# Two attention blocks of a decoder kernel: the projected result is added to the residual by VectorE straight from its PSUM bank

## The chip, the cores and the metric

The kernel runs on one core of one Trainium2 chip. The core has TensorE (matrix products), VectorE, ScalarE, GpSimd and the DMA queues that SyncE issues. The metric is the device time of one execution in microseconds (us), as the median of several runs. The profile comes from one more execution, whose own time stands beside its span below.

## What is computed

The input x is 32 sequences of 128 tokens with 128 features, the context 32 sequences of 77 tokens with 128 features. Six blocks follow one another, each added to the residual x: a recurrent time mix with its own feed-forward part, cross attention to the context with a causal mask, a mixture of experts, a state-space block, a second cross attention without mask, and a quantised feed-forward block.

```python
x = x + _L0_attn_ref(_layernorm(x), ...)                   # time mix
x = x + _L0_xattn_ref(_layernorm(x), ctx_1024, ctx_1024, ...)   # attention, layer 0
x = x + _L0_ffn_ref(_layernorm(x), ...)                    # experts
x = x + _L1_attn_ref(_layernorm(x), ...)                   # state space
x = x + _L1_xattn_ref(_layernorm(x), ctx_1024, ctx_1024, ...)   # attention, layer 1
x = x + _L1_ffn_ref(_layernorm(x), ...)                    # quantised feed-forward
```

Each attention has 16 heads of 8 features: queries from the normalised x, keys and values from the context, softmax over the 77 keys, and an output projection with bias. The changed code is the last step of an attention, in which its projected result is added to x, and the statistics of x (for the layernorm of the next block) that are taken behind it.

## The kernel before, in words

Everything is written by hand: each engine has a program of its own, and the engines are tied together by semaphores that count finished steps. Nothing reorders them: an engine takes its instructions in the order of its program, and a wait holds back all that stands behind it.

`attention_block` is called twice, for layer 0 and layer 1. A first part makes normalised x, queries and keys and adds the projection's bias to x. The second part, with which this case is concerned, goes through the 32 batches, one batch per slot, in four turns of eight. The helper `skewed` writes out each engine's order: it gets a list of stages with a lag for each, and in slot n it calls the stages in the order of the list, each for batch n plus its lag. Turns 1 and 2 are a hardware loop; turns 0 and 3 are written out plainly. For a batch n the work is:

- GpSimd, `masked` (L974, L976, L980): the keys and values of the batch, masked by head.
- TensorE, `score` (L1151 adds the causal mask, in layer 0 only; L1155): the scores of 16 heads in banks 0 to 3. It waits until VectorE has finished with the scores of the batch before.
- VectorE, `first`: maximum over the keys (L1024), then the subtraction of the maximum (L1027), both reading the scores from PSUM.
- ScalarE, `exponential` (L1085): the probabilities, not yet divided by their sum.
- TensorE, `turns` (L1162): three sets of transposes of the probabilities into banks 4 and 5; ScalarE, `copies` (L1104): three copies of these to SBUF.
- TensorE, `weights` with `weigh` (L1178), called the weighing below: the product with the values in columns 0 to 127 of bank 6 (even batches) or 7 (odd), and the sums of the probabilities in columns 128 to 255.
- ScalarE, `inverses` (L1090, L1092): one over the sums; VectorE, `weighed` (L1034): the product of the two, to SBUF.
- TensorE, `project` (L1191): the output projection, in columns 256 to 383 of the same bank.
- ScalarE, `outputs` (L1097): a copy of it to the SBUF tile y (one of two); GpSimd, `add` (L993): x plus y; VectorE, `stats` (L329): statistics of x.

The orders in one slot n before the change, with the batch of each stage:

| engine | order within slot n |
|---|---|
| TensorE | score n+1, transposes 0 and 1 of n, project n-2, transposes 2 of n, weighing n |
| VectorE | weighed n-2, statistics n-5, maximum and subtraction n+1 |
| ScalarE | inverses n-1, copy 0 of n, output copy n-2, copies 1 and 2 of n, exponential n+1 |
| GpSimd | masked n, addition n-3 |

The weighing of batch n writes the bank in which the projected result of batch n-2 lies, so it waits for whoever takes that result out:

```python
def weights(it, n):
    pe.wait_ge(g.sem, g.done(it, f"vm{n}"))
    pe.wait_ge(ay.sem, n_of(ay, it, "y", n - 2))
    weigh(it, n, 0, vm[:, n % 2])
    weigh(it, n, T, v_mask).then_inc(ef.sem, 1)
```

Here `ay` counts ScalarE's output copies, `gx` GpSimd's additions, `eo` TensorE's projections, and `n_of` gives the count that is reached once the named step of that batch is done.

Of the kernel before, what the change touches and what calls it, by code (L numbers as in the profile page):

```python
# [9 lines left out]
ACT = mybir.ActivationFunctionType  # L10
ALU = mybir.AluOpType
AX = mybir.AxisListType

B, T, C = 32, 128, 128
# [59 lines left out]
class Memory:  # L74
# [52 lines left out]
    def bank(self, i):  # L127
        return self.ps[:, i * W:(i + 1) * W]
# [718 lines left out]
def attention_block(nc, mem, ctx, layer, v_mask_in, tokens, split):  # L847
# [7 lines left out]
    def steps(name, names, ahead=1):  # L855

        if layer == 0:
            mem.attention_sems[name] = sem(name)
        turns = layer * (NIT + ahead) * len(names.split())
        return Steps(mem.attention_sems[name], names, ahead, turns)  # L860
# [27 lines left out]
    inv = mem.take(2, T)  # L888
    oT, y = (xl[:, rest + i * 2 * T:rest + (i + 1) * 2 * T].rearrange("p (q t) -> p q t", q=2) for i in range(2))
    bias = mem.take(C)  # L890
# [25 lines left out]
    eo = steps("pe_project", " ".join(f"out{n}" for n in range(NB)))  # L916
    ay = steps("act_out_copy", " ".join(f"y{n}" for n in range(NB)))
    gx = steps("pool_add", " ".join(f"x{n}" for n in range(NB)))
    g = steps("pool", " ".join(f"hi{n} km{n} vm{n}" for n in range(NB)))
# [11 lines left out]
    def batch(it, n):  # L931
        return bass.ds(it * NB + n, 1)

    with nc.Block() as block:
# [18 lines left out]
        def _(pool):  # L953
            pool.sem_inc(g.sem, g.credit())
            pool.sem_inc(gl.sem, gl.credit())
            pool.sem_inc(gx.sem, gx.credit())

# [30 lines left out]

            def add(it, n, final=False):
                x = mem.x[:, batch(it, n), :].rearrange("p a c -> p (a c)")  # L990
                pool.wait_ge(ay.sem, ay.done(it, f"y{n}"))
                pool.wait_ge(gb.sem, gb.done(it, "bias"))
                pool.tensor_tensor(x, x, y[:, n % 2], ALU.add).then_inc(gx.sem, 1)  # L993

            skewed(pool, NIT, NB, (0, masked), ("turn", lambda it: query_lows(it, 0)), (-3, add))

        @block.vector
        def _(dve):
            for s in (d, dm):
                dve.sem_inc(s.sem, s.credit())  # L1000
# [29 lines left out]
            def weighed(it, n, final=False):  # L1030
# [3 lines left out]
                dve.tensor_tensor(oT[:, n % 2], bank(6 + n % 2)[:, 0:T], inv[:, n % 2], ALU.mult).then_inc(dm.sem, 1)  # L1034

            def stats(it, n, final=False):
                dve.wait_ge(gx.sem, gx.done(it, f"x{n}"))
                take_stats(dve, mem, it, n)

            mem.stats_taken = True  # L1040
            skewed(dve, NIT, NB, (-2, weighed), (-5, stats), (1, first))

        @block.scalar
        def _(act):
            for s in (norm.act, aq, ah, a, af, ab, ay) + ((context.act,) if context else ()):
                act.sem_inc(s.sem, s.credit())
# [46 lines left out]

            def outputs(it, n, final=False):
                act.wait_ge(eo.sem, eo.done(it, f"out{n}"))
                act.wait_ge(gx.sem, n_of(gx, it, "x", n - 2))
                act.activation(y[:, n % 2], bank(6 + n % 2)[:, 2 * T:2 * T + C], ACT.Copy).then_inc(ay.sem, 1)  # L1097

            def copies(parts):
# [6 lines left out]

            skewed(act, NIT, NB, ("half_turn", lambda it: query_highs(it, 0)), (0, second_highs), (-1, inverses), (0, copies((0,))), (-2, outputs), (0, copies((1,))), (0, copies((2,))), (1, exponential))

        @block.tensor
        def _(pe):  # L1110
# [71 lines left out]
            def weights(it, n):  # L1182
                pe.wait_ge(g.sem, g.done(it, f"vm{n}"))
                pe.wait_ge(ay.sem, n_of(ay, it, "y", n - 2))
                weigh(it, n, 0, vm[:, n % 2])
                weigh(it, n, T, v_mask).then_inc(ef.sem, 1)
# [1197 lines left out]
```

## Time and profile before

| | us |
|---|---|
| median of 3 runs | 1233.73 |
| lowest, highest | 1232.64, 1234.37 |
| the profiled execution, its own time | 1233.32 |
| its span in the trace | 1231.5 |
| first maximum to last maximum, attention layer 0 | 245.76 to 403.90 |
| first maximum to last maximum, attention layer 1 | 896.66 to 1036.67 |

The two attention loops are thus some 158 and 140 us of the span. A view "in order of time" has a row for each instruction or merged run of like ones: its start and duration in us, the engine, the line of the kernel, the operation, what it writes and reads, how many, and in brackets the idle time of the engine just before it with the engine and line whose end released it. PE is a TensorE matmul, PEld a TensorE weight load, DVE is VectorE, ACT ScalarE, POOL GpSimd.

### The profile page before, as it was taken

To read this page: it belongs to the slowest core of one execution; us is meant where nothing else is said; L and a number is where in the kernel's file an instruction comes from. 1 tells how busy PE (TensorE), PEld (TensorE's weight loads), DVE (VectorE), ACT (ScalarE), POOL (GpSimd) and SP (SyncE) were. 2 spreads that over 40 slices of the span, in tenths; PEclk is the share of its full clock that TensorE was granted. 3 is DMA by queue.
4 is the path that set the end of the run, shared out by engine and by line. 5 is a ranking of instruction groups with operands and counts; after the bars stand their busy time and mean duration, and the time that the engine had idled before them with its cause. 6 is when DMAs were issued, how large, how long until landed. Compare 5 with 4: busy or idle time off the path is not lost. (4 is left out here: it accounts for less than half of the span.)

```text
span 1231.5 us, 24331 instructions
## 1 busy us (share of the span) xinstructions
PE 871.4 (71%) x7376; PEld 608.6 (49%) x7376; DVE 852.5 (69%) x1668; ACT 730.6 (59%) x1257; POOL 408.8 (33%) x456
## 2 busy tenths in 40 slices
PE   2873997589999772099999066678579998394007
PEld 1442676366666662078887033346256776142007
DVE  4999775256666570089998478877877776666994
ACT  3974643567777422088887058734468887277774
POOL 0000002346655167528888200000566665000000
PEclk9985898889999757599999579559879999597558
DMA  8900001101110013245552400000101010000002
GB/s 316 385 30 0 1 0 38 52 23 38 28 37 6 18 62 94 78 132 162 165 162 91 158 1 1 0 0 1 48 22 44 22 42 3 0 0 1 0 0 68
DMA packets 60303, 71.64 MB, mean 58 GB/s; under 512 B 6081, under 2 KB 39297, under 8 KB 60098
## 3 DMA queue, kind: packets, MB, share of 16 engines
q1 hardware_dynamic: 55088, 59.96, 15.9%
q0 software_dynamic: 4992, 10.36, 2.4%
q8 instruction: 39, 0.64, 0.2%
q10 hardware_dynamic: 146, 0.36, 0.1%
q14 instruction: 38, 0.31, 0.1%
HBM read 30.55 MB, written 30.02 MB: 49 GB/s over the span
## 5 line engine op out<-in xcount | busy, mean ns | idle before, releaser
L1024 DVE TENSOR_REDUCE attention<-psum 128x16 f32<-128x1232 f32 x64 | 92.3, 1442 | 101.0 <-PE psum L1155 100.9
L1398 POOL DMA_INDIRECT sorted_y<-experts x92 | 117.2, 1274 | 56.9 <-DVE experts L1528 29.1
L1104 ACT ACTIVATE attention<-psum 128x512 f32<-128x512 f32 x192 | 111.0, 595 | 36.6 <-PE psum L1162 36.1
L1162 PE MATMUL psum<-pack,attention 128*128 128x128 f32 x768 | 113.8, 285 | 6.6 <-ACT attention L1104 1.6
L958 POOL MEMSET attention<- 128x3072 f32 x2 | 5.3, 2660 | 338.6 <-POOLq L480 186.9
L1178 PE MATMUL psum<-attention 128*32 128x128 f32 x3072 | 112.3, 279 | 6.5
L1085 ACT ACTIVATE attention<-attention 128x1232 f32<-128x1232 f32 x64 | 78.9, 1232 | 45.1 <-DVE attention L1027 45.0
L1162 PEld LDWEIGHTS psum<-pack,attention 128*128 128x128 f32 x768 | 83.9, 143 | 30.5 <-issue 16.4
L1027 DVE TENSOR_TENSOR attention<-psum,attention 128x1232 f32<-128x1232 f32 x64 | 92.2, 1441 | 2.9
L1178 PEld LDWEIGHTS psum<-attention 128*32 128x32 f32 x3072 | 74.3, 109 | 38.4 <-ACT attention L1104 24.4
L980 POOL TENSOR_TENSOR attention<-attention 128x384 f32<-128x384 f32 x64 | 64.9, 1014 | 38.2 <-PE psum L1178 38.2
L1688 PE MATMUL psum<-experts_split 128*128 128x512 f32 x184 | 75.2, 409 | 1.0 <-DVE experts_split L1551 0.4
L1392 POOL DMA_INDIRECT sorted_h<-experts x64 | 61.6, 962 | 39.2 <-DVE experts L1465 20.0
L1690 PE MATMUL psum<-experts_split 128*128 128x512 f32 x184 | 72.7, 395 | 0.0
L1689 PE MATMUL psum<-experts_split 128*128 128x512 f32 x184 | 72.5, 394 | 0.0
L2089 PE MATMUL psum<-pack,ffn 128*1 128x128 f32 x5 | 1.8, 352 | 87.5 <-DVE ffn L2074 87.5
L993 POOL TENSOR_TENSOR x_res<-x_res,x_norm 128x128 f32<-128x128 f32 (+1 forms) x64 | 29.3, 458 | 91.7 <-ACT x_norm L1097 91.7
L1633 ACT ACTIVATE experts<-psum,experts 128x512 f32<-128x512 f32 x92 | 56.3, 700 | 2.3 <-PE psum L1690 2.3
L1155 PE MATMUL psum<-scores_split 32*128 32x308 f32 x768 | 46.3, 344 | 12.0 <-POOL scores_split L976 6.5
L239 ACT ACTIVATE rs<-rs 128x32 f32<-128x32 f32 x10 | 2.3, 229 | 81.6 <-DVE rs L208 71.9
L1696 PE MATMUL psum<-pack,experts 128*128 128x128 f32 x92 | 14.8, 286 | 49.0 <-DMA experts<-sorted_h 49.0
L2265 PE MATMUL psum<-ffn 128*128 128x512 f32 x96 | 45.5, 625 | 0.8 <-ACT ffn L2192 0.8
(321 smaller groups left out, 2299.3 us busy)
## 6 DMA issues: line engine op xcount, KB each, us to landing
sorted_h<-time_mix SPq DMA_DIRECT2D x65, 264.0 KB, 3.9
experts<-sorted_h SPq DMA_DIRECT2D x23, 264.0 KB, 3.2
experts<-in_w_moe SPq DMA_DIRECT2D x23, 260.0 KB, 2.7
experts<-in_w_moe SPq DMA_DIRECT2D x23, 256.0 KB, 3.0
attention<-attention SPq DMA_DIRECT2D x16, 154.0 KB
attention<-kv SPq DMA_DIRECT2D x16, 154.0 KB
pack<-in_pack SPq DMA_DIRECT2D x1, 2364.5 KB, 13.3
x_norm<-sorted_y SPq DMA_DIRECT2D x4, 512.0 KB, 5.4
```

The costliest lines, as they stand in the source:

```text
L980: pool.tensor_tensor(vm[:, n % 2], v_rows[:, p, b], v_mask, ALU.mult).then_inc(g.sem, 1)
L1024: dve.tensor_reduce(by_group(mx[:, n % 2].unsqueeze(2))[:, :, :, 0], scores, AX.X, ALU.max).then_inc(d.sem, 1)
L1027: dve.tensor_tensor(by_group(shifted[:, n % 2]), scores, by_group(mx[:, n % 2].unsqueeze(2).broadcast_to([128, H, S])), ALU.subtract).then ...
L1085: act.activation(prob[:, n % 2, 0:4 * GS], shifted[:, n % 2].rearrange("p h s -> p (h s)"), ACT.Exp, scale=ATT_SCALE).then_inc(a.sem, 1)
L1104: act.activation(pT[:, k], bank(4 + (NK * n + k) % 2), ACT.Copy).then_inc(af.sem, 1)
L1162: last = pe.transpose(bank(4 + (NK * n + k) % 2)[:, grp * T:(grp + 1) * T], prob[:, n % 2, grp * GS + 128 * k:grp * GS + 128 * k + 128], m ...
L1178: last = pe.matmul(bank(6 + n % 2)[rows, at:at + T], lhs[:, k, rows], pT[:, k, grp * T:(grp + 1) * T], start=(k == 0), stop=(k == NK - 1))
L1392: pool.indirect_dma_start(sorted_h, bass.IndirectOffsetOnAxis(slots[:, k, b:b + 1], 0), h_rows[:, b, :], None).then_inc(scattered, 16)
L1398: pool.indirect_dma_start(sorted_y, bass.IndirectOffsetOnAxis(dest[:, n, j:j + 1], 0), y_rows[:, p, j, :], None).then_inc(stored[p], 16)
L1688: pe.matmul(out, w_hi, x_lo, start=start, stop=False)
L1689: pe.matmul(out, w_lo, x_hi, start=False, stop=False)
L1690: return pe.matmul(out, w_hi, x_hi, start=False, stop=stop)
```

## The change

VectorE gets a stage `add` that waits for the projection, reads the result from bank 6 or 7 and adds it to x. ScalarE's stage `outputs`, GpSimd's stage `add` and the tile y are gone. The statistics stand at lag -3 rather than -5, and wait for VectorE's own addition. The weighing waits for that addition in place of ScalarE's copy; the new semaphore is `dr`. In VectorE's list of stages the addition, at lag -2, stands last, behind `first`.

```diff
-            def add(it, n, final=False):
-                x = mem.x[:, batch(it, n), :].rearrange("p a c -> p (a c)")
-                pool.wait_ge(ay.sem, ay.done(it, f"y{n}"))
-                pool.wait_ge(gb.sem, gb.done(it, "bias"))
-                pool.tensor_tensor(x, x, y[:, n % 2], ALU.add).then_inc(gx.sem, 1)
-
-            skewed(pool, NIT, NB, (0, masked), ("turn", lambda it: query_lows(it, 0)), (-3, add))
+            skewed(pool, NIT, NB, (0, masked), ("turn", lambda it: query_lows(it, 0)))
...
+            def add(it, n, final=False):
+                x = mem.x[:, batch(it, n), :].rearrange("p a c -> p (a c)")
+                dve.wait_ge(eo.sem, eo.done(it, f"out{n}"))
+                dve.wait_ge(gb.sem, gb.done(it, "bias"))
+                dve.tensor_tensor(x, x, bank(6 + n % 2)[:, 2 * T:2 * T + C], ALU.add).then_inc(dr.sem, 1)
+
             def stats(it, n, final=False):
-                dve.wait_ge(gx.sem, gx.done(it, f"x{n}"))
+                dve.wait_ge(dr.sem, dr.done(it, f"x{n}"))
                 take_stats(dve, mem, it, n)
 
             mem.stats_taken = True
-            skewed(dve, NIT, NB, (-2, weighed), (-5, stats), (1, first))
+            skewed(dve, NIT, NB, (-2, weighed), (-3, stats), (1, first), (-2, add))
...
-            def outputs(it, n, final=False):
-                act.wait_ge(eo.sem, eo.done(it, f"out{n}"))
-                act.wait_ge(gx.sem, n_of(gx, it, "x", n - 2))
-                act.activation(y[:, n % 2], bank(6 + n % 2)[:, 2 * T:2 * T + C], ACT.Copy).then_inc(ay.sem, 1)
-
...
-            skewed(act, NIT, NB, ("half_turn", lambda it: query_highs(it, 0)), (0, second_highs), (-1, inverses), (0, copies((0,))), (-2, outputs), (0, copies((1,))), (0, copies((2,))), (1, exponential))
+            skewed(act, NIT, NB, ("half_turn", lambda it: query_highs(it, 0)), (0, second_highs), (-1, inverses), (0, copies((0,))), (0, copies((1,))), (0, copies((2,))), (1, exponential))
...
             def weights(it, n):
                 pe.wait_ge(g.sem, g.done(it, f"vm{n}"))
-                pe.wait_ge(ay.sem, n_of(ay, it, "y", n - 2))
+                pe.wait_ge(dr.sem, n_of(dr, it, "x", n - 2))
```

VectorE's instructions in slots 3 and 4 of layer 0, before. TENSOR_REDUCE is the maximum, the 128x1232 one the subtraction, L1034 `weighed`.

```order
L1034 TENSOR_TENSOR x_norm<-psum,attention 128x128 [waits at0_pe_project,at0_act_inv,at0_pe_out]
L1024 TENSOR_REDUCE attention<-psum 128x16 [waits at0_dve_scores,at0_pe_scores]
L1027 TENSOR_TENSOR attention<-psum,attention 128x1232 [waits at0_act_exp,at0_dve_scores]
L1034 TENSOR_TENSOR x_norm<-psum,attention 128x128 [waits at0_pe_project,at0_act_inv,at0_pe_out]
L1024 TENSOR_REDUCE attention<-psum 128x16 [waits at0_dve_scores,at0_pe_scores]
L1027 TENSOR_TENSOR attention<-psum,attention 128x1232 [waits at0_act_exp,at0_dve_scores]
```

The same engine and slots now. L1032 is the addition, L1026 `weighed`, L1016 and L1019 are maximum and subtraction.

```order
L1026 TENSOR_TENSOR x_norm<-psum,attention 128x128 [waits at0_pe_project,at0_act_inv,at0_pe_out]
L329 BN_STATS bn<-x_res 128x6 [waits at0_dve_add]
L1016 TENSOR_REDUCE attention<-psum 128x16 [waits at0_dve_scores,at0_pe_scores]
L1019 TENSOR_TENSOR attention<-psum,attention 128x1232 [waits at0_act_exp,at0_dve_scores]
L1032 TENSOR_TENSOR x_res<-x_res,psum 128x128 [waits at0_pool_bias,at0_pe_project]
L1026 TENSOR_TENSOR x_norm<-psum,attention 128x128 [waits at0_pe_project,at0_act_inv,at0_pe_out]
L329 BN_STATS bn<-x_res 128x6 [waits at0_dve_add]
L1016 TENSOR_REDUCE attention<-psum 128x16 [waits at0_dve_scores,at0_pe_scores]
```

The addition stands directly behind the subtraction of the slot, and the statistics come two slots earlier than before.

TensorE's instructions of layer 0 from the scores of a batch to the first weighing, before:

```order
L1151 MATMUL psum<-attention 128x308 [waits at0_pool_split,at0_dve_scores,at0_pool]
L1151 MATMUL psum<-attention 128x308 x3
L1155 MATMUL psum<-scores_split 128x308 x12
L1162 MATMUL psum<-pack,attention 128x128 [waits at0_act_out,at0_act_exp]
L1162 MATMUL psum<-pack,attention 128x128 x3
L1162 MATMUL psum<-pack,attention 128x128 [waits at0_act_out]
L1162 MATMUL psum<-pack,attention 128x128 x3
L1191 MATMUL psum<-pack,x_norm 128x128 [waits at0_dve_out]
L1162 MATMUL psum<-pack,attention 128x128 [waits at0_act_out,at0_act_exp]
L1162 MATMUL psum<-pack,attention 128x128 x3
L1178 MATMUL psum<-attention 32x128 [waits at0_act_out,at0_act_out_copy,at0_pool]
```

And now (all lines are 7 lower):

```order
L1148 MATMUL psum<-scores_split 128x308 x12
L1155 MATMUL psum<-pack,attention 128x128 [waits at0_act_out,at0_act_exp]
L1155 MATMUL psum<-pack,attention 128x128 x3
L1155 MATMUL psum<-pack,attention 128x128 [waits at0_act_out]
L1155 MATMUL psum<-pack,attention 128x128 x3
L1184 MATMUL psum<-pack,x_norm 128x128 [waits at0_dve_out]
L1155 MATMUL psum<-pack,attention 128x128 [waits at0_act_out,at0_act_exp]
L1155 MATMUL psum<-pack,attention 128x128 x3
L1171 MATMUL psum<-attention 32x128 [waits at0_act_out,at0_dve_add,at0_pool]
```

Nothing moved on TensorE. Its first weighing matmul waits for VectorE's addition (`at0_dve_add`) where it waited for ScalarE's copy (`at0_act_out_copy`).

## Rows read from the trace of the kernel before

**Rows 1.** The page's part on busy time: engine, us, share, instructions.
```profile
PE 871.4 (71%) x7376; PEld 608.6 (49%) x7376; DVE 852.5 (69%) x1668; ACT 730.6 (59%) x1257; POOL 408.8 (33%) x456
```

**Rows 2.** Busy time by stretch, in us, with the granted clock behind the engines.
```profile
265.00:410.00 145.00, 138.58 (x2222) 98.58 (x2214) 92.15 (x114) 107.03 (x208) 84.66 (x118) 1.00 0.10 27
920.00:1040.00 120.00, 113.50 (x1980) 84.44 (x1982) 88.53 (x108) 98.75 (x195) 80.93 (x112) 1.00 0.11 28
770.00:810.00 40.00, 28.20 (x70) 15.94 (x70) 35.78 (x62) 26.50 (x55) 0.00 (x0) 0.50 0.00 0
```

**Rows 3.** In order of time: a plain slot of attention layer 0, n = 2.
```profile
261.92 1.44 DVE L1024 TENSOR_REDUCE attention<-psum 128x16 f32<-128x1232 f32 x1 [1.91 <-PE psum L1155]
...
263.14 0.28 ACT L1097 ACTIVATE x_norm<-psum 128x128 f32<-128x128 f32 x1
...
263.32 1.17 ACT L1104 ACTIVATE attention<-psum 128x512 f32<-128x512 f32 x2
263.39 1.44 DVE L1027 TENSOR_TENSOR attention<-psum,attention 128x1232 f32<-128x1232 f32 x1
263.50 0.46 POOL L993 TENSOR_TENSOR x_res<-x_res,x_norm 128x128 f32<-128x128 f32 x1 [1.72 <-ACT x_norm L1097]
263.79 0.38 PEld L1178 LDWEIGHTS psum<-attention 128*32 128x32 f32 x16 [0.17 <-issue]
...
264.54 0.81 PEld L1178 LDWEIGHTS psum<-attention 128*32 128x32 f32 x32 [0.38 <-ACT attention L1104]
...
264.75 0.28 DVE L1034 TENSOR_TENSOR x_norm<-psum,attention 128x128 f32<-128x128 f32 x1
...
265.56 0.70 PE L1151 MATMUL psum<-attention 128*128 128x308 bf16 x4
...
266.18 0.69 PE L1155 MATMUL psum<-scores_split 32*128 32x308 f32 x12
...
266.93 1.44 DVE L1024 TENSOR_REDUCE attention<-psum 128x16 f32<-128x1232 f32 x1 [1.90 <-PE psum L1155]
```

**Rows 4.** TensorE, the weighing of batch 1, in a slot without output copy.
```profile
258.77 1.84 PE L1178 MATMUL psum<-attention 128*32 128x128 f32 x48
```

**Rows 5.** Waits in attention layer 0: us in total, times, longest.
```profile
PEld psum L1178 <- ACT attention L1104: 11.6, 33, 0.4
```

**Rows 6.** In order of time: a looped slot of layer 0, weighing to next maximum.
```profile
345.18 0.40 PEld L1178 LDWEIGHTS psum<-attention 128*32 128x32 f32 x16 [0.17 <-issue]
...
348.61 1.44 DVE L1024 TENSOR_REDUCE attention<-psum 128x16 f32<-128x1232 f32 x1 [1.84 <-PE psum L1155]
```

**Rows 7.** The same stretch in layer 1, a looped slot and a plain one.
```profile
1003.09 0.40 PEld L1178 LDWEIGHTS psum<-attention 128*32 128x32 f32 x16 [0.17 <-issue]
...
1005.82 1.44 DVE L1024 TENSOR_REDUCE attention<-psum 128x16 f32<-128x1232 f32 x1 [1.14 <-PE psum L1155]
...
1034.16 0.38 PEld L1178 LDWEIGHTS psum<-attention 128*32 128x32 f32 x16 [0.17 <-issue]
...
1036.67 1.44 DVE L1024 TENSOR_REDUCE attention<-psum 128x16 f32<-128x1232 f32 x1 [1.07 <-PE psum L1155]
```

**Rows 8.** In order of time: the end of attention layer 1.
```profile
1045.52 0.29 DVE L1034 TENSOR_TENSOR x_norm<-psum,attention 128x128 f32<-128x128 f32 x1 [3.57 <-ACT attention L1092]
...
1045.86 0.30 PEld L1191 LDWEIGHTS psum<-pack,x_norm 128*128 128x128 f32 x2 [0.89 <-DVE x_norm L1034]
...
1046.39 0.28 ACT L1097 ACTIVATE x_norm<-psum 128x128 f32<-128x128 f32 x1 [0.79 <-PE psum L1191]
...
1047.23 0.29 DVE L329 BATCH_NORM_STATS2 bn<-x_res 128x6 f32<-128x128 f32 x1 [0.77 <-POOL x_res L993]
```

**Rows 9.** VectorE: batch 31's maximum in layer 0, batch 3's in layer 1.
```profile
403.90 1.44 DVE L1024 TENSOR_REDUCE attention<-psum 128x16 f32<-128x1232 f32 x1 [1.71 <-PE psum L1155]
...
911.18 1.44 DVE L1024 TENSOR_REDUCE attention<-psum 128x16 f32<-128x1232 f32 x1 [1.27 <-PE psum L1155]
```

**Rows 10.** TensorE: scores at the start of layer 0, at the low clock.
```profile
249.89 1.14 PE L1155 MATMUL psum<-scores_split 32*128 32x308 f32 x12
```

More of the change, by code:

```diff
@@ L888, in attention_block @@
     inv = mem.take(2, T)
-    oT, y = (xl[:, rest + i * 2 * T:rest + (i + 1) * 2 * T].rearrange("p (q t) -> p q t", q=2) for i in range(2))
+    oT = xl[:, rest:rest + 2 * T].rearrange("p (q t) -> p q t", q=2)
     bias = mem.take(C)
@@ L916, in attention_block @@
     eo = steps("pe_project", " ".join(f"out{n}" for n in range(NB)))
-    ay = steps("act_out_copy", " ".join(f"y{n}" for n in range(NB)))
-    gx = steps("pool_add", " ".join(f"x{n}" for n in range(NB)))
+    dr = steps("dve_add", " ".join(f"x{n}" for n in range(NB)))
     g = steps("pool", " ".join(f"hi{n} km{n} vm{n}" for n in range(NB)))
@@ L955, in _ @@
             pool.sem_inc(gl.sem, gl.credit())
-            pool.sem_inc(gx.sem, gx.credit())
             pool.memset(v_rows[:, :, :, :, :], 0.0).then_inc(cleared, 1)
@@ L987, in query_lows @@
                 pool.tensor_tensor(q_lo[:, p], chunk(q32, it, p), q_hi[:, p].bitcast(F32), ALU.subtract).then_inc(gl.sem, 1)
-            def add(it, n, final=False):
-                x = mem.x[:, batch(it, n), :].rearrange("p a c -> p (a c)")
-                pool.wait_ge(ay.sem, ay.done(it, f"y{n}"))
-                pool.wait_ge(gb.sem, gb.done(it, "bias"))
-                pool.tensor_tensor(x, x, y[:, n % 2], ALU.add).then_inc(gx.sem, 1)
-            skewed(pool, NIT, NB, (0, masked), ("turn", lambda it: query_lows(it, 0)), (-3, add))
+            skewed(pool, NIT, NB, (0, masked), ("turn", lambda it: query_lows(it, 0)))
         @block.vector
         def _(dve):
-            for s in (d, dm):
+            for s in (d, dm, dr):
                 dve.sem_inc(s.sem, s.credit())
@@ L1034, in weighed @@
                 dve.tensor_tensor(oT[:, n % 2], bank(6 + n % 2)[:, 0:T], inv[:, n % 2], ALU.mult).then_inc(dm.sem, 1)
+            def add(it, n, final=False):
[3 more added lines that the diff above has]
+                dve.tensor_tensor(x, x, bank(6 + n % 2)[:, 2 * T:2 * T + C], ALU.add).then_inc(dr.sem, 1)
             def stats(it, n, final=False):
-                dve.wait_ge(gx.sem, gx.done(it, f"x{n}"))
+                dve.wait_ge(dr.sem, dr.done(it, f"x{n}"))
                 take_stats(dve, mem, it, n)
             mem.stats_taken = True
-            skewed(dve, NIT, NB, (-2, weighed), (-5, stats), (1, first))
+            skewed(dve, NIT, NB, (-2, weighed), (-3, stats), (1, first), (-2, add))
         @block.scalar
         def _(act):
-            for s in (norm.act, aq, ah, a, af, ab, ay) + ((context.act,) if context else ()):
+            for s in (norm.act, aq, ah, a, af, ab) + ((context.act,) if context else ()):
                 act.sem_inc(s.sem, s.credit())
```

## The prediction

> **What bounds the kernel now.** I read the page's first part first [rows 1]: TensorE is the busiest engine with 71% of the span and VectorE follows with 69%, but that is a mean over six blocks with different limits. The change touches the two attention blocks alone, so I went to the busy time by stretch [rows 2]. In the steady part of the first attention TensorE is busy for 138.58 of 145 us, in the second for 113.50 of 120 us, both at a granted clock of 1.00, while VectorE has 92.15 and 88.53 us. There TensorE sets the pace and every other engine has room. VectorE looks like the natural place for one more short operation. A busy share doesn't say when the work is wanted, though, and for that I read one slot in order of time [rows 3].
>
> I call r the start of the maximum of batch n+1, which opens slot n on VectorE. In rows 3 r is 261.92. The maximum takes 1.44 us, the subtraction starts at r+1.47 and takes 1.44, so it ends at r+2.91. The next operation starts under its tail, at r+2.83. Beside it TensorE projects batch n-2, ScalarE copies the result at 263.14 (0.28 us), and TensorE begins the weighing of batch n at 263.79, that is r+1.87, 1.04 us before the subtraction ends. It runs 16 weight loads, stands still for 0.38 us for the last ScalarE copy of the probabilities, runs 32 more, scores batch n+2, and the next maximum starts at 266.93. The slot is 5.01 us long. The important thing in these rows is that weighing and subtraction run side by side.
>
> **What is removed.** ScalarE's copy, 0.28 us in each of 64 batches. It stands between the first copy of the probabilities and the other two. Does it hold anything up? The weighing of batch 1, whose slot has no such copy yet, started at 258.77, and the next two came after it at the same pace: 263.79 is 5.02 us later, and the next maximum 5.01 us after the last [rows 3, 4]. The last copy of the probabilities waits for TensorE's third set of transposes anyway. Ends for this term are 0 and the gap that the copy opens: 263.32 less 263.14 is 0.18 us a slot. I take 0, since neighbouring slots with and without it are equally long. GpSimd's addition goes too. Nothing but the statistics waits for it, and GpSimd had idled 1.72 us before it [rows 3], so I cost that at 0; what hides it is TensorE's 5.01 us.
>
> **What is added on VectorE.** One addition of 128x128 from a PSUM bank and SBUF. The nearest row has the same form, a product of PSUM and SBUF of that size: 0.28 us [rows 3]. Sixty-four of them are 18 us of VectorE's time, which its 1.9 us of idle before each maximum would hide if only VectorE's load counted. The statistics keep their price and come two slots earlier, where the result is already there.
>
> **The wait that comes with it.** The weighing of batch n writes the bank from which batch n-2's projected result must first be taken. Before, ScalarE took it at 263.14 to 263.42, ahead of the weighing at 263.79. After the change VectorE takes it, and the order on that engine is maximum n+1, subtraction n+1, then the addition of n-2. The engine works through its list in order, so the addition can't use the gap before the maximum. It starts at r+2.83 and ends at r+3.11. From the end of a VectorE result to TensorE's first weight load that waits for it the trace shows 0.05 us: 1045.52 plus 0.29 against 1045.86 [rows 8]. So the weighing starts at r+3.16, not r+1.87. Queued behind it on TensorE stand the scores of batch n+2, and for those the next maximum waits. That closes a circle: maximum, subtraction, addition, weighing, scores, maximum. Nothing in it overlaps any more.
>
> One thing is given back. By r+3.16 the last copy of the probabilities has long ended (263.32 plus 1.17 is r+2.57), so the pause of 0.38 us within the weighing goes. It stands 33 times with 11.6 us in the first attention [rows 5]. I take off 0.38 us in the plain slots and 0.36 in the looped ones, where 11.6/33 is 0.35.
>
> **Length of a slot after the change.** It is 3.16 us up to the start of weighing, plus the stretch from there to the next maximum, less the pause:
> - first attention, plain slots: 266.93-263.79 = 3.14, less 0.38 = 2.76; slot 5.92 us [rows 3]
> - first attention, slots inside the hardware loop: 348.61-345.18 = 3.43, less 0.36 = 3.07; slot 6.23 us [rows 6]
> - second attention, plain (its scores have no mask matmuls): 1036.67-1034.16 = 2.51, less 0.38 = 2.13; slot 5.29 us [rows 7]
> - second attention, looped: 1005.82-1003.09 = 2.73, less 0.36 = 2.37; slot 5.53 us [rows 7]
>
> **How many slots.** The weighings of batches 0 and 1 wait for no earlier addition. Those of batches 2 to 29 lie between the maxima of batches 3 and 31: 28 intervals. The loop holds turns 1 and 2, 16 slots, and 12 are plain. Before, these 28 took 403.90-261.92 = 141.98 us in the first attention and 1036.67-911.18 = 125.49 in the second [rows 3, 7, 9]. After, 16x6.23+12x5.92 = 170.7 and 16x5.53+12x5.29 = 152.0. That is +28.7 and +26.5 us.
>
> **Ends of the blocks.** The weighing of batch 30 is delayed too, but the transposes behind it waited for the exponential anyway, so I put +0.3 us on each block. At the very end copy, GpSimd's addition and the statistics run one after the other, 1046.39 to 47.23 before the statistics start [rows 8]. Now the addition takes 0.28 and the statistics follow at once: -0.5 us on each block. Together -0.4.
>
> **Sum.** 28.7+26.5-0.4 = +54.8 us. The profiled execution took 1233.32 us, with a span of 1231.5, and the median of the runs shown is 1233.73. So 1233.3+54.8 = 1288.
>
> **Rivals.**
> *The wait costs nothing, and the kernel is not slower.* The mechanism is in the slot itself: if TensorE reached the weighing only at r+3.16 or later, the addition would be in time. That is the deciding point. It reaches it at r+1.87 here, so it would need 1.3 us more work between scores and weighing, or VectorE would have to start its maximum that much earlier, which it can't, as it waits for the scores. If it held, at best the 0.18 us behind ScalarE's copy came back in 56 slots, 10 us, with 1 us at the ends: 1222; with nothing coming back, 1233. For it speaks only VectorE's idle time. That the edit doesn't move the addition is excluded by the order of the instructions. Faster 3%, no change 3%.
>
> *The pause stays.* If weight loads after the 16th are slow for a reason other than ScalarE's copy, 0.37 us stay in each of 56 slots: +21 us, 1309. The trace names ScalarE as releaser in all 33 places, which speaks against it. Smaller losses belong here too, such as an issue gap like the 0.17 us at 263.79 [rows 3] behind the new wait inside the loops, 32x0.17 = 5 us. 13%.
>
> *TensorE loses its clock.* After the change its work of under 5 us is spread over 5.3 to 6.2 us, with a gap of 1.5 us before each weighing. The trace has a stretch in the state-space block where TensorE is busy 28.20 of 40 us and the granted clock is 0.50, its lower level of 1.2 GHz [rows 2]; the row doesn't tell whether the clock fell there or before. At the low clock the scores took 1.14 us in place of 0.69 [rows 3, 10]. With the same ratio of 1.65 on the mask matmuls (0.70 us) and on the weighing (1.2 us of loads) a slot grows by 0.45+0.45+0.8 = 1.7 us in the first attention and 1.25 in the second, 28x2.95 = +83 us, 1371; 1330 if the low clock holds half of the time. Against it: the gap is short, and batches follow evenly. The Trainium skill speaks for this rival: its page "TensorE: Matmul & The Clock Gate", section "A second HAM failure mode: psum-queue depth-cycling", tells of a kernel whose short idles between groups of matmuls made the clock swing between its two levels. In both steady stretches of rows 2 the clock is 1.00 throughout, though pauses of 0.2 to 0.4 us recur there; no row shows a recurring gap of 1.5 us. 7%.
>
> **How the numbers follow.** The sum as worked out, within 10 us either way (1278 to 1298), 74%; the pause stays 13%; clock 7%; not slower 6%. For the range I take the sum with a gain of 0.18 us in each slot below (1278, and a little more in case semaphore and issue gaps shrink too: 1272), and the first slower rival above, 1312. That leaves out the clock and the two cases without a loss, some 15%. A measurement of this kernel can tell about 0.2% from no change. Faster by more than that 3%, within it 3%, slower 94%.
>
> **What would show it.** In the profile after: maxima 5.9 and 6.2 us apart in the first attention, 5.3 and 5.5 in the second; a new wait of weighing for VectorE's addition, near 1.5 us and some 58 times, 85 to 90 us in all; TensorE's pause for ScalarE within the weighing gone; the idle time before the maximum longer, not shorter, in spite of VectorE's extra work; the clock at 1.00. ScalarE's busy time falls by 18 us, GpSimd's by 29, VectorE's rises by 18. The prediction is wrong if the maxima stay 5.0 us apart, or if the weighing starts before the subtraction's end.

## The result and the profile after

| | before | after |
|---|---|---|
| median, us | 1233.18 (4 runs) | 1288.23 (4 runs, 1287.29 to 1289.85) |
| ratio | | 1.0448, 95% interval 1.0431 to 1.0464 |
| span of the profiled execution | 1231.5 | 1286.9 |
| 28 intervals of maxima, attention layer 0 | 141.98 | 170.85 |
| the same, layer 1 | 125.49 | 153.19 |

The change costs 55 us. The two rows of intervals hold 28.9 and 27.7 of it, 56.6 together; the rest of the span gave back 1.2. The span grew by 55.4.

The kernel after, its page, busy time (answers to [rows 1]):

```profile
PE 860.5 (67%) x7376; PEld 614.4 (48%) x7376; DVE 868.9 (68%) x1732; ACT 723.5 (56%) x1193; POOL 379.2 (29%) x392
```

VectorE has 16.4 us more work than before and TensorE 10.9 less; no engine is busier than TensorE was before (871.4 us), and the kernel is 4.5% slower. So the loss is waiting. Busy time by stretch, with the granted clock behind the five engines (answers to [rows 2]):

```profile
265.00:430.00 165.00, 126.15 (x2106) 96.80 (x2106) 95.63 (x136) 97.82 (x169) 70.17 (x87) 1.00 0.09 23
940.00:1095.00 155.00, 114.39 (x2082) 92.54 (x2080) 100.69 (x142) 102.72 (x177) 72.56 (x90) 1.00 0.10 26
```

TensorE falls from 138.58 of 145 us to 126.15 of 165, and its clock stays at 1.00. In order of time, the plain slot that stands in [rows 3], after the change; r is 262.51:

```profile
262.51 1.44 DVE L1016 TENSOR_REDUCE attention<-psum 128x16 f32<-128x1232 f32 x1 [1.90 <-PE psum L1148]
...
263.33 0.38 PE L1184 MATMUL psum<-pack,x_norm 128*128 128x128 f32 x2
...
263.98 1.44 DVE L1019 TENSOR_TENSOR attention<-psum,attention 128x1232 f32<-128x1232 f32 x1
264.50 0.60 ACT L1097 ACTIVATE attention<-psum 128x512 f32<-128x512 f32 x1 [0.32 <-PE psum L1155]
265.34 0.28 DVE L1032 TENSOR_TENSOR x_res<-x_res,psum 128x128 f32<-128x128 f32 x1
...
265.69 1.28 PEld L1171 LDWEIGHTS psum<-attention 128*32 128x32 f32 x48 [1.47 <-issue]
...
267.17 0.38 PEld L1144 LDWEIGHTS psum<-attention 128*128 128x128 bf16 x4 [0.20 <-issue]
...
268.55 1.44 DVE L1016 TENSOR_REDUCE attention<-psum 128x16 f32<-128x1232 f32 x1 [2.53 <-PE psum L1148]
```

The projected result lies ready at 263.71 (L1184), and VectorE takes it at 265.34, when the subtraction is nearly through. The addition ends at 265.62, and TensorE's first weight load of the weighing follows at 265.69, r+3.18, where it was r+1.87. All 48 loads then run without the pause. The chain is serial: maximum, subtraction, addition, weighing, scores, next maximum at r+6.04. VectorE idles for 2.53 us before that maximum, more than the 1.90 us before the change, though it has more to do.

The name behind the 1.47 us deserves a look. The view of waits doesn't speak of VectorE at all (stretch 265 to 430 us):

```profile
PEld psum L1171 <- issue: 33.0, 21, 1.7
PE psum L1171 <- issue: 31.6, 23, 1.5
```

The first weighing matmul waits for three semaphores, and the profile couldn't put the wait down to one of them; in other slots it names GpSimd's keys, which had long been made. A reader who went by the releaser's name would look in the wrong place. The neighbouring rows in time show it: the weight loads start 0.06 to 0.07 us after the addition's end, in 58 of 58 slots with this wait, whatever name stands in brackets.

### The profile page after: what moved, and what is told of

Its sections match the earlier page's. It is cut to its first block and busy times, and to the rows that moved or that the text cites. A ratio compares the mean times of both kernels' runs of the same rounds, so it can differ in the third digit from the quotient of the medians.

```text
span 1286.9 us, 24231 instructions
## 1 busy us (share of the span) xinstructions
PE 860.5 (67%) x7376; PEld 614.4 (48%) x7376; DVE 868.9 (68%) x1732; ACT 723.5 (56%) x1193; POOL 379.2 (29%) x392
## 5 line engine op out<-in xcount | busy, mean ns | idle before, releaser
L1016 DVE TENSOR_REDUCE attention<-psum 128x16 f32<-128x1232 f32 x64 | 92.3, 1442 | 140.8 <-PE psum L1148 140.8
L1171 PE MATMUL psum<-attention 128*32 128x128 f32 x3072 | 98.8, 275 | 79.5 <-issue 65.2
L1097 ACT ACTIVATE attention<-psum 128x512 f32<-128x512 f32 x192 | 108.0, 596 | 72.6 <-PE psum L1155 72.6
L1171 PEld LDWEIGHTS psum<-attention 128*32 128x32 f32 x3072 | 81.8, 110 | 94.5 <-issue 72.9
L1019 DVE TENSOR_TENSOR attention<-psum,attention 128x1232 f32<-128x1232 f32 x64 | 92.3, 1442 | 2.9
L1385 POOL DMA_INDIRECT sorted_h<-experts x64 | 61.6, 962 | 48.1 <-DVE experts L1458 28.9
L974 POOL TENSOR_TENSOR scores_split<-x_norm,pack 128x308 fp32r<-128x308 f32 x64 | 45.6, 712 | 0.0
## 6 DMA issues: line engine op xcount, KB each, us to landing
pack<-in_pack SPq DMA_DIRECT2D x1, 2364.5 KB, 12.8
```

Source lines behind the costliest of these rows:

```text
L1016: dve.tensor_reduce(by_group(mx[:, n % 2].unsqueeze(2))[:, :, :, 0], scores, AX.X, ALU.max).then_inc(d.sem, 1)
L1019: dve.tensor_tensor(by_group(shifted[:, n % 2]), scores, by_group(mx[:, n % 2].unsqueeze(2).broadcast_to([128, H, S])), ALU.subtract).then ...
L1097: act.activation(pT[:, k], bank(4 + (NK * n + k) % 2), ACT.Copy).then_inc(af.sem, 1)
L1171: last = pe.matmul(bank(6 + n % 2)[rows, at:at + T], lhs[:, k, rows], pT[:, k, grp * T:(grp + 1) * T], start=(k == 0), stop=(k == NK - 1))
```

## The experiments

The theory: the weighing now waits for an addition that stands behind the subtraction in VectorE's order, and this closes a circle. The rivals: VectorE's extra load; the loss of ScalarE and GpSimd as helpers; the earlier statistics. All times are medians, beside runs of the kernel before on the same chip.

| kernel | us | ratio to before (95%) |
|---|---|---|
| the change | 1288.23 | 1.0448 (1.0431 to 1.0464) |
| e1_other_bank | 1228.52 | 0.9953 (0.9938 to 0.9968) |
| e2_between | 1229.11 | 0.9963 (0.9951 to 0.9975) |
| e3_order_only | 1283.49 | 1.0403 (1.0383 to 1.0422) |
| e4_load_only | 1234.04 | 0.9997 (0.9987 to 1.0007) |
| e5_double_add | 1301.10 | 1.0553 (1.0537 to 1.0569) |
| e6_late_stats | 1289.65 | 1.0451 (1.0435 to 1.0467) |
| e7_spare_copy | 1227.98 | 0.9955 (0.9941 to 0.9969) |
| e8_later_pool_add | 1229.39 | 0.9955 (0.9941 to 0.9968) |
| e9_spare_pool_add | 1229.44 | 0.9963 (0.9950 to 0.9977) |
| e10_looped_address | 1233.85 | 0.9996 (0.9986 to 1.0006) |

Mean distance of the maxima in the profiles, in us ("plain" is batch 3 to 8, "looped" batch 8 to 24):

| kernel | layer 0 plain | looped | layer 1 plain | looped |
|---|---|---|---|---|
| before | 5.02 | 5.12 | 4.42 | 4.53 |
| the change | 6.04 | 6.15 | 5.41 | 5.52 |
| e1_other_bank | 5.02 | 4.97 | 4.42 | 4.46 |
| e2_between | 5.02 | 4.97 | 4.44 | 4.52 |
| e3_order_only | 6.00 | 5.92 | 5.41 | 5.29 |
| e4_load_only | 5.02 | 5.12 | 4.42 | 4.54 |
| e5_double_add | 6.23 | 6.34 | 5.61 | 5.82 |
| e6_late_stats | 6.03 | 6.15 | 5.41 | 5.52 |
| e7_spare_copy | 5.02 | 5.00 | 4.42 | 4.47 |
| e8_later_pool_add | 5.02 | 4.99 | 4.42 | 4.47 |
| e9_spare_pool_add | 5.02 | 5.01 | 4.42 | 4.47 |
| e10_looped_address | 5.02 | 5.15 | 4.42 | 4.56 |

### The wait taken away: e1_other_bank

```diff
-                dve.tensor_tensor(x, x, bank(6 + n % 2)[:, 2 * T:2 * T + C], ALU.add).then_inc(dr.sem, 1)
+                dve.tensor_tensor(x, x, bank(7 - n % 2)[:, 2 * T:2 * T + C], ALU.add).then_inc(dr.sem, 1)
...
-                pe.wait_ge(dr.sem, n_of(dr, it, "x", n - 2))
+                pe.wait_ge(dr.sem, n_of(dr, it, "x", n - 3))
...
-                pe.matmul(bank(6 + n % 2)[:, 2 * T:2 * T + C], oT[:, n % 2], mem.mat(f"oT{layer}"), start=True, stop=True).then_inc(eo.sem, 1)
+                if n + 1 < NB:
+                    pe.wait_ge(ab.sem, ab.done(it, f"ln{n + 1}"))
+                elif not final:
+                    pe.wait_ge(ab.sem, ab.done(it + 1, "ln0"))
+                pe.matmul(bank(7 - n % 2)[:, 2 * T:2 * T + C], oT[:, n % 2], mem.mat(f"oT{layer}"), start=True, stop=True).then_inc(eo.sem, 1)
```

> The changed kernel, but the projection of batch n-2 is written into the bank of batch n-1, so the weighing of batch n waits for the addition of batch n-3, done a slot earlier. VectorE's order and load are those of the changed kernel. Theory (the wait of the weighing for an addition behind the subtraction makes the loss): weighing and subtraction run side by side again, the maxima are 5.0 and 5.1 us apart in the first attention and 4.4 and 4.5 in the second, and the time is that of before less 1 us at the two ends: 1232 us, within 4. Rival (VectorE's 18 us of extra work, or the loss of ScalarE and GpSimd as helpers, make it): the time stays near 1288.

Measured: 1228.5 us, 60 us less than the change. VectorE does the same work in the same order (DVE 868.4 us busy against 868.9). e1_other_bank in order of time, a plain slot:

```profile
267.54 1.44 DVE L1016 TENSOR_REDUCE attention<-psum 128x16 f32<-128x1232 f32 x1 [1.51 <-PE psum L1148]
...
269.42 0.38 PEld L1171 LDWEIGHTS psum<-attention 128*32 128x32 f32 x16 [0.17 <-issue]
...
270.18 0.81 PEld L1171 LDWEIGHTS psum<-attention 128*32 128x32 f32 x32 [0.38 <-ACT attention L1097]
270.37 0.28 DVE L1032 TENSOR_TENSOR x_res<-x_res,psum 128x128 f32<-128x128 f32 x1
...
272.56 1.44 DVE L1016 TENSOR_REDUCE attention<-psum 128x16 f32<-128x1232 f32 x1 [1.51 <-PE psum L1148]
```

The weighing starts at r+1.88 again, and the addition runs beside it at r+2.83, at the same place in VectorE's order as after the change, where nobody waits for it. The whole loss was that wait. The slot is 5.02 us, VectorE's idle time before the maximum 1.51, so this is where its extra work is hidden. But the kernel is also faster than the one before, by 5.8 us where the theory had 1. Of the 5.4 us by which its span is shorter, 3.6 lie in the 56 intervals, and there in the looped slots alone (4.97 us for 5.12 in layer 0); the other 1.8 lie outside them. The gain in the looped slots is taken up below.

The wait guards a bank: the weighing writes columns 0 to 255 of it, and the addition reads columns 256 to 383 of the same one. On that the Trainium skill, "PSUM — Partial Sum Buffer", section "PSUM bank collisions raise a hardware error", says that a different address in the same bank and the same group of 32 partitions still collides, so that two engines are to be kept apart by bank and not by columns. No run here left the wait out.

### The addition in another place of the same order: e2_between

```diff
                 dve.tensor_reduce(by_group(mx[:, n % 2].unsqueeze(2))[:, :, :, 0], scores, AX.X, ALU.max).then_inc(d.sem, 1)
+
+            def subtract(it, n):
                 dve.wait_ge(d.sem, d.done(it, f"max{n}"))
...
-            skewed(dve, NIT, NB, (-2, weighed), (-3, stats), (1, first), (-2, add))
+            skewed(dve, NIT, NB, (-2, weighed), (-3, stats), (1, first), (-2, add), (1, subtract))
```

> The changed kernel with the addition between maximum and subtraction instead of behind the subtraction. Theory: the projection ends about 1.2 us after the maximum's start, so the addition starts right behind the maximum and ends about r+1.65, before TensorE comes to the weighing at r+1.87; the wait for it is gone. The subtraction ends 0.2 us later, which the first attention hides (its scores wait for TensorE), while in the second the transposes wait for the exponential behind it: 28 times 0.2 us. 1233 + 5.6 - 1 = 1238 us. Rival (VectorE's load): near 1288.

Measured: 1229.1 us. e2_between in order of time, a plain slot of layer 1:

```profile
1015.46 1.44 DVE L1016 TENSOR_REDUCE attention<-psum 128x16 f32<-128x1232 f32 x1 [1.28 <-PE psum L1150]
...
1016.82 0.28 DVE L1034 TENSOR_TENSOR x_res<-x_res,psum 128x128 f32<-128x128 f32 x1
1017.01 1.43 DVE L1021 TENSOR_TENSOR attention<-psum,attention 128x1232 f32<-128x1232 f32 x1
1017.33 0.38 PEld L1173 LDWEIGHTS psum<-attention 128*32 128x32 f32 x16 [0.17 <-issue]
```

The addition ends at r+1.64, before TensorE comes to the weighing at r+1.87. This is the deciding point of the rival, reached from VectorE's side: an addition that is there by then costs nothing. Two sizes in what I expected (1238 us) were off. The subtraction starts at r+1.55, only 0.08 later than the r+1.47 without the addition, not 0.2, and the slots of layer 1 are only 0.02 to 0.06 us longer than in e1_other_bank; and, as there, the time fell below that of before. The profile is of an execution of 1232.6 us, the longest of this kernel's eight.

### The order without the work, the work without the order: e3_order_only and e4_load_only

```diff
                 pe.wait_ge(ay.sem, n_of(ay, it, "y", n - 2))
+                if n + 1 < NB:
+                    pe.wait_ge(d.sem, d.done(it, f"sub{n + 1}"))
+                elif not isinstance(it, int) or it < NIT - 1:
+                    pe.wait_ge(d.sem, d.done(it + 1, "sub0"))
                 weigh(it, n, 0, vm[:, n % 2])
```

> The kernel before, ScalarE's copy and GpSimd's addition kept, with one more wait: the weighing of batch n waits for the subtraction of batch n+1. No work moves. Theory: the circle of maximum, subtraction, weighing and scores closes without the addition, 0.20 us shorter than in the changed kernel: slots of 5.83 and 5.95 us in the first attention, 5.2 and 5.3 in the second, about 0.8 us more than before in 56 slots: 1233 + 45 = 1278 us. Rival (the extra addition on VectorE and not the order makes the loss): 1233 us.

```diff
                 dve.wait_ge(eo.sem, n_of(eo, it, "out", n - 2))
+                dve.wait_ge(sz.sem, n_of(sz, it, "z", n - 1))
+                dve.tensor_tensor(spare[:, :], bank(6 + n % 2)[:, 0:T], inv[:, n % 2], ALU.mult).then_inc(sz.sem, 1)
                 dve.tensor_tensor(oT[:, n % 2], bank(6 + n % 2)[:, 0:T], inv[:, n % 2], ALU.mult).then_inc(dm.sem, 1)
```

> The kernel before, with one more VectorE operation of 128x128 from PSUM and SBUF per batch (its result unused), right ahead of the product of weighed values and inverse sums, which is where the addition of the changed kernel stands in VectorE's order; TensorE's weighing does not wait for it. Theory: VectorE's 1.0 to 1.9 us of idle before each maximum hides it: 1233 us, within 2. Rival (VectorE's load makes the loss): 64 times 0.20 to 0.28 us, 1246 to 1251 us, or more.

Measured: with the wait alone and no work moved 1283.5 us, with the work alone 1234.0. The order by itself makes 49 of the 55 us; the load by itself none that can be measured. The wait alone cost 5 us more than I expected. e3_order_only in order of time, a plain slot and then a looped one:

```profile
270.82 1.44 DVE L1027 TENSOR_TENSOR attention<-psum,attention 128x1232 f32<-128x1232 f32 x1
...
272.49 1.28 PEld L1178 LDWEIGHTS psum<-attention 128*32 128x32 f32 x48 [1.44 <-POOL scores_split L974]
...
330.48 1.44 DVE L1027 TENSOR_TENSOR attention<-psum,attention 128x1232 f32<-128x1232 f32 x1
...
331.97 1.25 PEld L1178 LDWEIGHTS psum<-attention 128*32 128x32 f32 x48 [1.41 <-DVE attention L1027]
```

In the plain slot 0.23 us pass from the subtraction's end at 272.26 to the first weight load, not 0.05; in the looped slot it is the expected 0.05, and there the profile names VectorE rightly. So the excess lies in the plain slots: 6.00 us for an expected 5.83, while the looped ones have 5.92 for 5.95. The first matmul waits for four semaphores here, one more than in the change; why the plain slots start later was not tried. In the plain slot the name in brackets, GpSimd's keys, is again not what was waited for. The 49 us therefore hold a delay that the change does not have: some 0.16 us (0.23 for 0.07) in 24 plain slots, 4 us. By that estimate the order is worth 45 us, and the addition's own 0.20 us in each of 56 slots, 11 us, makes up the 56.6 us by which the intervals grew.

### The price of the addition doubled: e5_double_add

```diff
+                dve.tensor_tensor(spare[:, :], x, bank(6 + n % 2)[:, 2 * T:2 * T + C], ALU.add)
                 dve.tensor_tensor(x, x, bank(6 + n % 2)[:, 2 * T:2 * T + C], ALU.add).then_inc(dr.sem, 1)
```

> The changed kernel with the addition issued twice, the first time into a tile that nobody reads, so the price of one 128x128 operation behind the subtraction is doubled. Theory (the addition lies on the circle): short VectorE operations start 0.20 us apart, so each of 57 slots grows by 0.20 us: +11 us, 1300 us. Rival (the addition's own time is hidden and only its place in the order counts): 1288 us.

Measured: 1301.1 us, +12.9. The plain slots grow by 0.20 us, as expected, the looped ones by 0.20 in layer 0 and 0.30 in layer 1, of which 0.10 stays unexplained. An operation of the same size that is free in e4_load_only costs its full start-to-start time once it stands on the circle.

### The statistics: e6_late_stats

```diff
-            skewed(dve, NIT, NB, (-2, weighed), (-3, stats), (1, first), (-2, add))
+            skewed(dve, NIT, NB, (-2, weighed), (-5, stats), (1, first), (-2, add))
```

> The changed kernel with the statistics two slots later again, as in the kernel before. Theory: they stand behind the addition and ahead of a wait of 1.8 to 2.5 us for the scores, in either place, so nothing changes but the last rows: 1288 us, within 2. Rival (statistics that follow the addition closely hold up VectorE): a gain of several us.

Measured: 1289.65 us, and the slots are the same to 0.01 us. The move of the statistics plays no part.

### Why taking two helpers away gained 5 us: e7 to e10

In e1_other_bank the looped slots are 0.15 us shorter than before (0.08 in layer 1), though the prediction priced both removed steps at nothing. Of the gain, 3.6 us are in these slots; what lies outside them was not traced. e7_spare_copy puts a copy of the same size back on ScalarE, read from a constant tile:

```diff
+            def outputs(it, n, final=False):
+                act.wait_ge(eo.sem, eo.done(it, f"out{n}"))
+                act.wait_ge(ay.sem, n_of(ay, it, "y", n - 2))
+                act.activation(y[:, n % 2], mem.mat("ident"), ACT.Copy).then_inc(ay.sem, 1)
...
-            skewed(act, NIT, NB, ("half_turn", lambda it: query_highs(it, 0)), (0, second_highs), (-1, inverses), (0, copies((0,))), (0, copies((1,))), (0, copies((2,))), (1, exponential))
+            skewed(act, NIT, NB, ("half_turn", lambda it: query_highs(it, 0)), (0, second_highs), (-1, inverses), (0, copies((0,))), (-2, outputs), (0, copies((1,))), (0, copies((2,))), (1, exponential))
```

> The kernel of e1_other_bank with ScalarE's copy back in its old place, between the first copy of the probabilities and the other two, with the same wait for the projection; it copies a constant 128x128 tile and nobody reads the result. It isolates what the copy costs ScalarE. In the looped slots of e1_other_bank the maxima were 4.97 us apart where they were 5.12 before (second attention 4.46 and 4.53). Theory: the copy makes that difference, so 5.12 and 4.53 come back and the time rises by 16 times 0.15 plus 16 times 0.08, about 3.5 us: 1232 us. Rival (GpSimd's addition or something else made it): 1228.5 us.

Measured: 1228.0 us; the theory missed and its rival held. ScalarE's copy is free, or nearly (0.03 us per looped slot in layer 0). The spare copy does not read PSUM, as the real one did; e8_later_pool_add below keeps the real one. That leaves GpSimd. The kernel before, GpSimd and TensorE's first score weights in a looped slot of layer 0, in order of time:

```profile
345.15 0.46 POOL L993 TENSOR_TENSOR x_res<-x_res,x_norm 128x128 f32 x1 [2.08 <-ACT x_norm L1097]
...
345.56 0.70 POOL L974 TENSOR_TENSOR scores_split<-attention,pack 128x308 fp32r<-128x308 f32 x1
...
346.23 0.71 POOL L976 TENSOR_TENSOR scores_split<-x_norm,pack 128x308 fp32r<-128x308 f32 x1
...
347.15 0.38 PEld L1151 LDWEIGHTS psum<-attention 128*128 128x128 bf16 x4 [0.39 <-issue]
```

GpSimd had 2.08 us of idle time, but it spent it waiting for ScalarE's fresh copy, and behind that wait stood the masked keys. They were done at 346.94, and the scores that need them started 0.21 us later, after a gap of 0.39 us where the plain slots have 0.20. e8_later_pool_add changes one number in the kernel before:

```diff
-            skewed(pool, NIT, NB, (0, masked), ("turn", lambda it: query_lows(it, 0)), (-3, add))
+            skewed(pool, NIT, NB, (0, masked), ("turn", lambda it: query_lows(it, 0)), (-4, add))
```

> The kernel before with one number changed: GpSimd's addition stands one slot later in its order (lag -4 for -3). Before, it waited in each slot for ScalarE's fresh copy (2.08 us idle in a looped slot of the first attention) and the masking of the next keys, for which TensorE's scores wait, stood behind it. Theory (that wait in GpSimd's order, not ScalarE's copy itself, made the looped slots 0.15 us longer than in e1_other_bank): with a copy that is a slot old there is nothing to wait for, and the maxima of looped slots come 4.98 us apart, 4.46 in the second attention; 16 times 0.14 plus 16 times 0.07 us less: 1230 us, within 1.5. Rival (it isn't GpSimd's wait): the time of before, 1233.5 us.

Measured: 1229.4 us and looped slots of 4.99 and 4.47 us. e8_later_pool_add, the same operations in order of time:

```profile
333.29 0.46 POOL L993 TENSOR_TENSOR x_res<-x_res,x_norm 128x128 f32 x1
333.71 0.70 POOL L974 TENSOR_TENSOR scores_split<-attention,pack 128x308 fp32r<-128x308 f32 x1
334.37 0.70 POOL L976 TENSOR_TENSOR scores_split<-x_norm,pack 128x308 fp32r<-128x308 f32 x1
337.14 0.38 PEld L1151 LDWEIGHTS psum<-attention 128*128 128x128 bf16 x4 [0.20 <-issue]
```

The addition doesn't wait, and the keys are ready 2 us ahead. For the opposite proof, e9_spare_pool_add adds an unused addition on GpSimd to e7_spare_copy, with the old wait, and ScalarE's copy waits for GpSimd again as it did before:

```diff
+            def add(it, n, final=False):
+                pool.wait_ge(ay.sem, ay.done(it, f"y{n}"))
+                pool.wait_ge(gx.sem, n_of(gx, it, "x", n - 1))
+                pool.tensor_tensor(spare[:, :], mem.mat("ident"), y[:, n % 2], ALU.add).then_inc(gx.sem, 1)
```

> The kernel of e7_spare_copy (ScalarE's copy back, unused), and GpSimd gets an unused addition of 128x128 in the old place with the old wait for the copy. VectorE still makes the real addition, from the other bank. Theory: the looped slots are 5.12 and 4.53 us again, and the time rises by 3.5 us above the 1228 of e7_spare_copy: 1231.5 us. Rival: 1228 us.

Measured: 1229.4 us, looped slots of 5.01 and 4.47; the loss did not come back. The real addition reads x at an address that depends on the loop. There the order of the instructions has the wait as an instruction of its own (the row with ISA), ahead of the addition:

```
L993 ISA [waits at0_pool_bias,at0_act_out_copy]
L993 TENSOR_TENSOR x_res<-x_res,x_norm 128x128
```

In e9_spare_pool_add seven of the loop's eight additions carry the wait themselves. e10_looped_address lets the unused addition read a batch of the queries, at an address that depends on the loop:

```diff
-    spare = mem.take(C)
+    spare = (mem.take(C), bias_row)
...
-                pool.wait_ge(gx.sem, n_of(gx, it, "x", n - 1))
-                pool.tensor_tensor(spare[:, :], mem.mat("ident"), y[:, n % 2], ALU.add).then_inc(gx.sem, 1)
+                pool.wait_ge(gb.sem, gb.done(it, "bias"))
+                pool.tensor_tensor(spare[n % 2], q32[:, batch(it, n), :].rearrange("p a c -> p (a c)"), y[:, n % 2], ALU.add).then_inc(gx.sem, 1)
```

> The kernel of e9_spare_pool_add, but GpSimd's unused addition now reads a batch of the queries at an address that depends on the loop, as the real addition read x, so that in the hardware loop its wait stands in an instruction of its own ahead of the address. Theory (GpSimd's wait for ScalarE's fresh copy, with the address worked out behind it, pushed the masked keys past TensorE in the looped slots of the kernel before): looped slots of 5.12 us in the first attention and 4.53 in the second, 16 times 0.11 plus 16 times 0.06 above e9_spare_pool_add, 2.7 us: 1232 us. Rival (the address plays no part): 1229.4 us.

Measured: 1233.85 us, looped slots of 5.15 and 4.56: the loss is back. One looped slot each of e9_spare_pool_add and then of e10_looped_address, with ScalarE's unused copy, GpSimd's addition and the masked keys behind it, and TensorE's first score weights:

```profile
333.81 0.31 ACT L1104 ACTIVATE x_norm<-pack 128x128 f32<-128x128 f32 x1
...
334.19 0.41 POOL L994 TENSOR_TENSOR attention<-pack,x_norm 128x128 f32<-128x128 f32 x1 [1.97 <-ACT x_norm L1104]
...
335.22 0.70 POOL L978 TENSOR_TENSOR scores_split<-x_norm,pack 128x308 fp32r<-128x308 f32 x1
...
336.18 0.39 PEld L1158 LDWEIGHTS psum<-attention 128*128 128x128 bf16 x4 [0.23 <-issue]
```

```profile
334.89 0.31 ACT L1104 ACTIVATE x_norm<-pack 128x128 f32<-128x128 f32 x1
...
335.40 0.46 POOL L994 TENSOR_TENSOR attention<-attention,x_norm 128x128 f32<-128x128 f32 x1 [2.17 <-ACT x_norm L1104]
...
336.48 0.70 POOL L978 TENSOR_TENSOR scores_split<-x_norm,pack 128x308 fp32r<-128x308 f32 x1
...
337.44 0.39 PEld L1158 LDWEIGHTS psum<-attention 128*128 128x128 bf16 x4 [0.40 <-issue]
```

From the copy's end to the addition's start it is 0.07 us in the first and 0.20 in the second, with 0.05 us more in the addition itself. Those 0.18 us are what pushes the keys past TensorE: the score weights start 0.26 us behind the keys' end in both, but TensorE's gap ahead of them is 0.23 us in the first, hardly more than the 0.20 of a slot that doesn't wait, and 0.40 in the second. The kernel before has 0.26 us between copy and addition (344.61 plus 0.28 to 345.15).

The edit changes more than the address: the addition has other operands and another target, and its second wait is another one. A plain slot of e10_looped_address tells them apart:

```profile
273.42 0.31 ACT L1104 ACTIVATE x_norm<-pack 128x128 f32<-128x128 f32 x1
273.81 0.45 POOL L994 TENSOR_TENSOR attention<-attention,x_norm 128x128 f32<-128x128 f32 x1 [1.37 <-ACT x_norm L1104]
```

With the same operands and a constant address it is 0.08 us from copy to addition, so the 0.12 to 0.13 us belong to the loop. The longer addition stands in plain slots too, so its 0.05 us belong to the operands. Whether the address or the wait in an instruction of its own costs the time was not separated.

e1_other_bank, e2_between and e8_later_pool_add all beat both kernels, at 0.995 to 0.996 of the time before; they can't be told from one another.

## Why the forecast came out, and where its steps missed

The prediction named 1288 us for a measured 1288.2. That the sum is within 1 us is partly luck, since its errors cancel: the intervals grew by 28.9 and 27.7 us where it had 28.7 and 26.5, and the ends gave back 1.2 us for 0.4.

- **The mechanism** held. The weighing starts at r+3.18 for r+3.16, in plain slots and in the looped one shown below; e1_other_bank and e3_order_only show that this wait, and only it, makes the loss.
- **The addition's price** held: 0.28 us, starting under the subtraction's tail at r+2.83; e5_double_add shows it on the path, e4_load_only free off it.
- **The pause given back** was sized too large. The 48 loads take 1.28 us in one piece, where taking off the whole pause leaves 0.38 and 0.81 us. So 0.29 us come back, not 0.38, and the plain slots are 6.04 and 5.41 us where I had 5.92 and 5.29.
- **The looped slots** were forecast at 6.23 and 5.53 us and measured 6.15 and 5.52. The same error would have made them longer than forecast. What made up for it is the step "GpSimd's addition goes, cost 0", which failed: before, GpSimd's wait delayed the scores in these slots, by 0.13 us of the 0.15 that e1_other_bank gains in layer 0 (e8_later_pool_add), and the stretch of 3.43 us from weighing to maximum [rows 6] that I carried over contained that delay. After the change the same stretch is 2.94 us (rows below), where 3.43 less 0.36 would be 3.07: 0.30 us came back from the pause, and 0.19 because TensorE's gap ahead of the scores fell from 0.39 to 0.20. I had read 1.72 us of idle time as room, without asking what stood behind that wait on GpSimd.
- **ScalarE's copy at 0** held, or nearly (0.03 us a looped slot, e7_spare_copy), and the reason did too: in neighbouring slots with and without it the pace is the same.
- **The ends of the blocks**: -0.4 us was forecast, and the span outside the 56 intervals is 1.2 us shorter.
- **The rival "the pause stays"** is out: the 48 loads stand in one row. **The rival of the clock** is out: 1.00 in both stretches, in spite of a gap of 1.5 us in each slot. What the Trainium skill tells of one kernel, on the page "TensorE: Matmul & The Clock Gate", section "A second HAM failure mode: psum-queue depth-cycling", a clock that swings with short idles, does not show in this trace. **The rival "the wait costs nothing"** is out for the change, as the weighing starts 1.3 us later; its deciding point was right, and e2_between meets it.
- **The signs in the profile**: idle time before the maxima rose, from 100.9 to 140.8 us; GpSimd fell by 29.6 us, as forecast. VectorE rose by 16.4 for 18. The new wait stands 58 times, with 1.47 to 1.73 us each and 91 us in all, for 85 to 90, but it does not carry VectorE's name. ScalarE fell by 7.1 us, not 18. Part of its work had overlapped in time: the copy with its neighbour (263.14 plus 0.28 against 263.32 in [rows 3]), and the first step of the inverses with the end of the exponential (264.87 plus 1.23 against 266.00 in the same slot of the trace). After the change that second overlap is gone too, as the sums come later (265.46 plus 1.23 against 267.29). Twice 0.10 us in 64 batches is 12.8 us, by estimate nearly all of what was missing; no run tried it.

The kernel after, a looped slot of layer 0, in order of time:

```profile
329.65 1.44 DVE L1016 TENSOR_REDUCE attention<-psum 128x16 f32<-128x1232 f32 x1 [2.48 <-PE psum L1148]
...
332.83 1.28 PEld L1171 LDWEIGHTS psum<-attention 128*32 128x32 f32 x48 [1.62 <-POOL scores_split L974]
...
334.31 0.38 PEld L1144 LDWEIGHTS psum<-attention 128*128 128x128 bf16 x4 [0.20 <-issue]
...
335.77 1.44 DVE L1016 TENSOR_REDUCE attention<-psum 128x16 f32<-128x1232 f32 x1 [2.47 <-PE psum L1148]
```

## What to carry to other kernels

When a step moves to another engine, ask where in that engine's order it comes to stand and what the next reader or writer of its buffer then waits for; free time on the engine says nothing about that. If the wait is for a bank, another place in the order, or another bank for the result, can take it away: both gave 60 us here. An idle engine that waits in order holds back everything behind the wait, so an idle time of 2 us before an addition can still be on the critical path.

## What was new about the hardware

A stream of 48 weight loads that takes 0.38 plus 0.81 us, 1.19 together, when it is split by a pause (the kernel before) takes 1.28 us in one piece (the change). In e10_looped_address a wait ahead of an addition whose address depends on the hardware loop cost GpSimd 0.12 to 0.13 us more from the releasing copy to the start (0.20 against 0.08 in its own plain slots and 0.07 in e9_spare_pool_add); with an addition that was 0.05 us longer, that was enough for some 4 us over the kernel. And in the change the profile put a wait of 1.5 us in every slot, on three semaphores, down to "issue" or to an engine that had long been done; in e3_order_only it did so in the plain slots and named VectorE rightly in the looped ones.
